# Four attention tiles in two early pairs, and a reordered drain, in a sparse-attention and routed-FFN kernel

## The chip, the core and the metric

The kernel runs as one program on one core of a Trainium2 chip. The core has five engines that matter here: PE (TensorE, matrix products and transpositions into PSUM), DVE (VectorE), ACT (ScalarE), POOL (GpSimd, which here issues indirect DMAs) and SP (SyncE, which here issues plain DMAs). Each runs its own instructions in program order and waits on semaphores for the others. The metric is the device time of one execution in microseconds (us).

## The reference

4096 tokens of width 512 pass through a layer norm, an attention with a sparse mask, a second layer norm, and a feed-forward layer with a light branch for all tokens and a heavy one for 512 routed tokens.

```python
q, k, v = y @ W_q.T + b_q, y @ W_k.T + b_k, y @ W_v.T + b_v       # y = layernorm(x)
z = scale * (q @ k.T) * adj                                       # 1 entry of adj in 1024 is set
attn = softmax(where(z == 0, -10000, z), axis=1)
x = x + relu(attn @ v)
...
s = einsum('bnd,d->bn', layernorm(x), routing_token)              # 50 steps of coordinate descent, top 512
x = x + ffn_light(layernorm(x)) + scatter(ffn_heavy(routed) at sel_idx)
```

A row of `adj` has some four set entries on average and at most 16, so the kernel gathers the listed rows of y for each token instead of forming the 4096 x 4096 scores.

## The kernel before

Three stages follow one another, with a barrier of all engines between them. `scan_and_project` reads `adj`, lists the set entries of each row and projects the queries (to 267 us of the trace). `attend_listed` is the sparse attention, the only stage whose code changes (267 to 645 us). `feed_forward` is the rest.

`attend_listed` works on 32 tiles (NT) of 128 tokens. Tokens are sorted by how many entries they have, so a tile u needs `K_OF[u]` gathered rows per token, its chunks: 160 in all, `CHUNK0[u]` being the first of tile u. `MEMBERS` gives the tiles' order in groups of four (GROUP); the second half takes the groups in reverse order. The work is a software pipeline that is written out by hand: every engine runs `for step in range(LAST_STEP)`, and `at(step, lag)` says which tile is due at a stage of that lag:

- step u: POOL gathers a piece of the chunks of u's group (`gather`, lines 864 and 851; the group's chunks are split evenly over its four steps, `PIECE0`), and DVE takes their dot products with the tile's queries (`dots`, line 1058). At steps 4 to 11 POOL also issues two `scatter_record` DMAs behind each piece.
- MIX (4): the softmax of a whole group at its first tile (DVE `maxima`, ACT `exps` at line 952, DVE `weights`); ACT writes one diagonal matrix of weights per chunk (`diagonals`, line 965); PE sums the gathered rows with them (`mix_rows`, line 903).
- TURN_MIX (5): ACT copies the mix out of PSUM (`leave_mix`), PE transposes it (`turn_mix`), ACT and DVE split it into fp16 halves (`high_mix`, `low_mix` at line 1090).
- VALUES (6): PE multiplies by W_v (`values`, line 921), ACT applies the ReLU (`leave_values`), DVE adds the residual (`residual`, line 1097) and takes the routing dot product (`routes`), ACT the squares; SP stores x1 (line 825).
- NORM (10): DVE computes scales for a group of four (`gains`, 16 small instructions), ACT normalises a tile (`norms`, line 1000). LEAVE_Y2 (11): PE transposes it (`turn_y2`, line 931), ACT and DVE split it (`high_y2` at line 1006, `low_y2` at line 1131), SP stores it (line 829).

Three waits matter below. SP issues nothing of this stage's stores before the load of the second half of the record table, which waits for the last of POOL's scatters; the buffer `y2_t` has two places, so `high_y2(u)` waits until the store of tile u-2 has landed; `norms(u)` waits until tile u-2 has been transposed:

```python
sp.wait_ge(rank_out, 16 * HALF)                  # SP, ahead of all stores
sp.dma_start(rk[:, HALF:NT, :]..., rank_halves[1]).then_inc(rk_in, 16)
...
wait(act, y2t_out[u % 2], 16 * (u // 2))         # high_y2(u)
wait(act, y2_full, u - 1)                        # norms(u)
wait(dve, x1_out[u % X1R], 16 * (u // X1R))      # residual(u), X1R = 5
```

Of the kernel before, what the change touches and what calls it, by code (L numbers as in the profile page):

```python
# [52 lines left out]
MEMBERS = ((8, 9, 10, 11), (2, 4, 6, 7), (1, 3, 5, 12), (0, 13, 14, 15))  # L53
# [673 lines left out]

def at(step, lag):

    return step - lag if 0 <= step - lag < NT else None  # L730
# [3 lines left out]
PIECE0 = [CHUNK0[u - u % GROUP] + u % GROUP * (CHUNK0[u - u % GROUP + GROUP] - CHUNK0[u - u % GROUP]) // GROUP for u in range(NT)]  # L734
# [23 lines left out]
def attend_listed(nc, keep, rtok, qytab, ranktab, nattab, x1tab, y2ttab, sem):  # L758
# [5 lines left out]
    with ExitStack() as ctx:  # L764
# [55 lines left out]
        with nc.Block() as block:  # L820
            @block.sync
            def _(sp):
                def store_x1(u):
                    sp.wait_ge(x1_ready, u + 1)
                    sp.dma_start(x1_tiles[u], x1[:, u % X1R]).then_inc(x1_out[u % X1R], 16)

                def store_y2t(u):
                    sp.wait_ge(y2_low, u + 1)
                    sp.dma_start(y2ttab[u], y2_t[:, u % 2].rearrange("p k e t -> p (k e t)")).then_inc(y2t_out[u % 2], 16)

                sp.dma_start(rt_row[:, :], rtok.partition_broadcast(P)).then_inc(const_in, 16)
                sp.wait_ge(rank_out, 16 * HALF)
                sp.dma_start(rk[:, HALF:NT, :].rearrange("p b n -> p (b n)"), rank_halves[1]).then_inc(rk_in, 16)
                for step in range(LAST_STEP):
                    if at(step, VALUES) is not None:
                        store_x1(step - VALUES)
# [46 lines left out]
            def _(pe):  # L883
# [4 lines left out]
                def turn_rest(g):  # L888
                    pe.wait_ge(rr_ready, g + 1)
                    wait(pe, rr_left, g)  # L890
                    for r in range(GROUP):
                        last = pe.transpose(rr_bank[:, r, :], rr[:, r, :], ident16[:, :])
                    last.then_inc(rr_full, 1)

                def mix_rows(u):
                    b = u % 2
                    if u % GROUP == 0:
                        turn_rest(u // GROUP)
# [6 lines left out]
                    pe.wait_ge(rr_left, u // GROUP + 1)  # L905
                    pe.matmul(u_bank[b][:, :], rr_t[:, u // GROUP % 2, u % GROUP, :], keep["ym"][:, :], start=False, stop=True,
# [27 lines left out]
                for step in range(LAST_STEP):  # L934
                    if at(step, VALUES) is not None:
                        values(step - VALUES)
                    if at(step, TURN_MIX) is not None:
                        turn_mix(step - TURN_MIX)
                    if at(step, TURN_Y2) is not None:
                        turn_y2(step - TURN_Y2)  # L940
                    if at(step, MIX) is not None:
                        mix_rows(step - MIX)
# [5 lines left out]
            def _(act):  # L948
                def exps(g):
                    mine = z[:, g * GROUP:(g + 1) * GROUP, :]  # L950
# [3 lines left out]
                def rest_rows(g):  # L954
                    act.wait_ge(rr_full, g + 1)
                    wait(act, mix_done, GROUP * (g - 1))
                    act.activation(rr_t[:, g % 2], rr_bank[:, :, :], ACT.Copy).then_inc(rr_left, 1)

                def diagonals(u):
                    act.wait_ge(w_ready, u // GROUP + 1)  # L960
# [47 lines left out]
                for step in range(LAST_STEP):  # L1008
                    if at(step, TURN_MIX) is not None:
                        leave_mix(step - TURN_MIX)  # L1010
                    if at(step, MIX) is not None and (step - MIX) % GROUP == 0:
                        exps((step - MIX) // GROUP)
                    if at(step, MIX) is not None:
                        diagonals(step - MIX)
                    if at(step, VALUES) is not None:
                        leave_values(step - VALUES)
                    if at(step, TURN_MIX) is not None:
                        high_mix(step - TURN_MIX)
# [8 lines left out]
                    if at(step, OWN) is not None:  # L1027
# [3 lines left out]
            def _(dve):  # L1031
# [19 lines left out]
                def dots(p):  # L1051
                    dve.wait_ge(y_in[p % QP], gathered(p))
                    wait(dve, routed, p - VALUES)
# [9 lines left out]
                def maxima(g):  # L1063
                    mine = slice(g * GROUP, (g + 1) * GROUP)
                    zg = z[:, mine, 0:MOST]
                    dve.wait_ge(dots_done, CHUNK0[GROUP * (g + 1)])
                    soften.step(dve.tensor_tensor(zg, zg, valid[:, mine, :], ALU.mult))
                    soften.step(dve.tensor_scalar(fill[:, :, :], zg, 0.0, MASKED, ALU.is_equal, ALU.mult))
                    soften.step(dve.tensor_tensor(zg, zg, fill[:, :, :], ALU.add))
                    soften.step(dve.tensor_reduce(top[:, :], z[:, mine, :], AX_X, ALU.max))  # L1070
                    dve.tensor_tensor(z[:, mine, :], z[:, mine, :], top[:, :].unsqueeze(2).broadcast_to([P, GROUP, MOST + 1]),
                                      ALU.subtract).then_inc(arg_ready, 1)

                def weights(g):
                    mine = slice(g * GROUP, (g + 1) * GROUP)
                    zg, one_e = z[:, mine, 0:MOST], z[:, mine, MOST:MOST + 1]
                    dve.wait_ge(e_ready, g + 1)
                    soften.step(dve.tensor_reduce(sum_e[:, :], zg, AX_X, ALU.add))
                    soften.step(dve.scalar_tensor_tensor(den[:, :], z[:, mine, MOST], float(N - MOST), sum_e[:, :], ALU.mult, ALU.add))
                    soften.step(dve.reciprocal(rden[:, :], den[:, :]))  # L1080
                    soften.step(dve.tensor_tensor(zg, zg, one_e.broadcast_to([P, GROUP, MOST]), ALU.subtract))
                    dve.tensor_tensor(zg, zg, rden[:, :].unsqueeze(2).broadcast_to([P, GROUP, MOST]), ALU.mult).then_inc(w_ready, 1)  # L1082
                    wait(dve, rr_full, g)
                    soften.step(dve.scalar_tensor_tensor(rest[:, :], z[:, mine, MOST], float(N), rden[:, :], ALU.mult, ALU.mult))
                    soften.step(dve.tensor_copy(rr[:, :, 0:2], rest[:, :].unsqueeze(2).broadcast_to([P, GROUP, 2])))
                    dve.tensor_tensor(rr[:, :, 2], rest[:, :], rr[:, :, 0], ALU.subtract).then_inc(rr_ready, 1)
# [15 lines left out]
                def routes(u):  # L1102
                    step = min(NT - 1, u + VALUES)
# [37 lines left out]
                for step in range(LAST_STEP):  # L1141
                    if at(step, MIX) is not None and (step - MIX) % GROUP == 0:
                        maxima((step - MIX) // GROUP)
                        if NG // 2 <= (step - MIX) // GROUP + 2 < NG:
                            choose((step - MIX) // GROUP + 2)
                        weights((step - MIX) // GROUP)
                    if at(step, 0) is not None:
                        dots(step)
# [7 lines left out]
                    if at(step, NORM) is not None and (step - NORM) % GROUP == 0:  # L1156
                        gains((step - NORM) // GROUP)
                    if at(step, VALUES) is not None:
                        residual(step - VALUES)
                    if at(step, TURN_MIX) is not None:  # L1160
                        low_mix(step - TURN_MIX)
                    if at(step, LEAVE_Y2) is not None:
                        low_y2(step - LEAVE_Y2)
                    if at(step, VALUES) is not None:
                        routes(step - VALUES)
# [908 lines left out]
```

## Time and profile before

| | us |
|---|---|
| median of 3 runs (lowest, highest) | 880.21 (875.55, 880.56) |
| the profiled execution, its own time | 879.01 |
| its span, first to last instruction | 877.3 |
| attention stage, start of the first and end of the last instruction of DVE | 267.8 to 641.6 |

The span is told in us from its start. In a row of the timeline stand the start, the duration, the engine, the line of the kernel, the operation, what is written from what, and a count where rows are merged; a bracket gives the engine's idle time just before and what ended it. PE's clock is given as a share of its full speed (1.0 is 2.4 GHz, 0.5 is 1.2 GHz). An SPq row is the time in which SP's queue issues a DMA, not its transfer.

### The profile page before, as it was taken

To read this page: it belongs to the slowest core of one execution; us is meant where nothing else is said; L and a number is where in the kernel's file an instruction comes from. 1 tells how busy PE (TensorE), PEld (TensorE's weight loads), DVE (VectorE), ACT (ScalarE), POOL (GpSimd) and SP (SyncE) were. 2 spreads that over 40 slices of the span, in tenths; PEclk is the share of its full clock that TensorE was granted. 3 is DMA by queue.
4 is the path that set the end of the run, shared out by engine and by line. 5 is a ranking of instruction groups with operands and counts; after the bars stand their busy time and mean duration, and the time that the engine had idled before them with its cause. 6 is when DMAs were issued, how large, how long until landed. Compare 5 with 4: busy or idle time off the path is not lost. (4 is left out here: it accounts for less than half of the span.)

```text
span 877.3 us, 10487 instructions
## 1 busy us (share of the span) xinstructions
PE 672.3 (77%) x3209; PEld 324.2 (37%) x3209; DVE 575.4 (66%) x1686; ACT 467.0 (53%) x719; POOL 432.8 (49%) x422
## 2 busy tenths in 40 slices
PE   5667566756870267869997989999549989699896
PEld 2323233333330123324443434444225545244342
DVE  4897785778975545468858598764525489657500
ACT  3778697966890134436747366767527570027300
POOL 2245467578625777777767477573100034441000
PEclk9867888979795587989998999999859998899999
DMA  9999999999965655589988588711258757762000
GB/s 339 398 410 400 343 353 392 413 365 411 374 239 179 212 182 176 175 269 274 272 260 267 185 278 270 242 51 73 96 193 289 247 170 247 237 212 91 1 24 25
DMA packets 82822, 211.22 MB, mean 241 GB/s; under 512 B 13125, under 2 KB 14149, under 8 KB 82761
## 3 DMA queue, kind: packets, MB, share of 16 engines
q1 hardware_dynamic: 59784, 139.60, 43.2%
q0 software_dynamic: 22976, 70.90, 26.3%
q8 instruction: 28, 0.46, 0.2%
q14 instruction: 34, 0.27, 0.1%
HBM read 166.85 MB, written 43.61 MB: 240 GB/s over the span
## 5 line engine op out<-in xcount | busy, mean ns | idle before, releaser
L864 POOL DMA_INDIRECT y_src<-qytab,idx x160 | 164.8, 1030 | 56.7 <-issue 47.2
L452 DVE FIND_INDEX8 raw<-ones,adj_sb 128x8 uint32<-128x1032 f32 x128 | 154.5, 1225 | 0.0
L903 PE MATMUL u_bank<-y_src,diag 128*128 128x512 f32 x320 | 147.7, 610 | 3.4 <-ACT diag L965 3.4
L1058 DVE CUSTOM_DVE_ANT_0 dot_junk<-own_src,y_src,rk 128x512 f32<-128x512 f32 x160 | 110.5, 750 | 53.4 <-DMA y_src<-qytab,idx 51.6
L564 ACT ACTIVATE counted_junk<-adj_sb 128x4096 f16<-128x4096 uint32 x32 | 115.9, 3621 | 14.6 <-DMA adj_sb<-in_adj 14.6
L921 PE MATMUL o_bank<-wv,mix_t 128*128 128x512 f16 x384 | 100.4, 418 | 29.6 <-DVE mix_t L1090 29.6
L687 PE MATMUL ps_q<-m_hl,y_t 128*128 128x512 f16 x384 | 103.8, 410 | 12.6 <-ACT q L581 6.6
L903 PEld LDWEIGHTS u_bank<-y_src,diag 128*128 128x128 f32 x320 | 59.9, 195 | 68.4 <-issue 67.8
L386 POOL TENSOR_SCALAR y<-xg,mv,rstd 128x512 f32<-128x512 f32 x32 | 66.5, 2078 | 31.8 <-DMA qytab<-y 27.7
L1615 POOL DMA_INDIRECT out<-res,tok x32 | 31.9, 995 | 97.1 <-DVE res L1678 95.0
L667 PE MATMUL ps_t<-ident,y_rows 128*128 128x128 f16 x256 | 23.9, 249 | 62.8 <-POOL y_rows L391 62.7
L921 PEld LDWEIGHTS o_bank<-wv,mix_t 128*128 128x128 f16 x384 | 37.5, 105 | 82.8 <-DVE mix_t L1090 32.1
L391 POOL TENSOR_TENSOR y_rows<-y,y_rows 128x512 f16<-128x512 f32 x32 | 37.1, 1159 | 46.6 <-ACT y_rows L570 46.6
L1097 DVE CUSTOM_DVE_ANT_0 x<-val,x_tok 128x512 f32<-128x512 f32 x32 | 22.2, 694 | 55.7 <-ACT val L989 51.6
L965 ACT ACTIVATE diag<-ident,z 128x128 f32<-128x128 f32 x160 | 49.9, 389 | 12.0 <-DVE z L1082 12.0
L575 ACT ACTIVATE y_t<-ps_t 128x1024 f16<-128x1024 f16 x32 | 32.8, 1026 | 39.5 <-PE ps_t L667 39.4
L2005 PE MATMUL ps_h<-res,w1l_hl 128*128 128x512 f16 x192 | 50.3, 387 | 2.4 <-DMA res<-y2ttab 2.4
L2022 PE MATMUL ps_o<-w2l_hl,g_hl 128*128 128x512 f16 x192 | 51.9, 394 | 0.0
L851 POOL DMA_INDIRECT own_src<-qytab,tok x32 | 33.3, 1040 | 37.2 <-POOLq L84 15.4
L878 POOL DMA_INDIRECT nattab<-shares,tok x32 | 32.4, 1011 | 37.7 <-DVE shares L1126 28.6
L687 PEld LDWEIGHTS ps_q<-m_hl,y_t 128*128 128x128 f16 x384 | 31.5, 101 | 41.1 <-issue 17.2
L994 ACT ACTIVATE square_junk<-x,mean_neg 128x512 f32<-128x512 f32 x32 | 23.0, 720 | 43.6 <-DVE mean_neg L1100 43.4
(339 smaller groups left out, 1222.8 us busy)
## 6 DMA issues: line engine op xcount, KB each, us to landing
adj_sb<-in_adj SPq DMA_DIRECT2D x32, 2048.0 KB, 11.7
xg<-in_x SPq DMA_DIRECT2D x8, 1024.0 KB, 13.4
qytab<-y SPq DMA_DIRECT2D x32, 256.0 KB, 11.2
qytab<-q SPq DMA_DIRECT2D x32, 256.0 KB, 11.1
x1tab<-x SPq DMA_DIRECT2D x32, 256.0 KB, 4.5
y2ttab<-y_t SPq DMA_DIRECT2D x32, 256.0 KB, 3.9
res<-y2ttab SPq DMA_DIRECT2D x8, 1024.0 KB, 5.6
res<-x1tab SPq DMA_DIRECT2D x8, 1024.0 KB, 6.1
```

Source lines behind the costliest of these rows:

```text
L386: pool.tensor_scalar(y32[:, t % 4], xg[:, g % 2, s], mv[:, g % 2, s, 0:1], rstd[:, g % 2, s:s + 1], ALU.subtract, ALU.mult).then_inc(y_rea ...
L391: pool.tensor_tensor(y_rows[:, t % 3, 1, :], y32[:, t % 4], y_rows[:, t % 3, 0, :], ALU.subtract).then_inc(rows_low, 1)
L452: last = dve.max_index(raw[:, t // GROUP % 2, t % GROUP, r * FIRST:(r + 1) * FIRST], ones8[:, :], adj_sb[:, t % ADJ, r, :])
L564: act.activation(counted_junk[:, :].rearrange("p (r j) -> p r j", r=SEGS), adj_sb[:, t % ADJ, :, 0:SEG].bitcast(U32), ACT.Sign, accum_out= ...
L687: pe.matmul(ps_q[t % 2][:, :], y_t[:, t % 3, e, c, :], m_hl[:, c, f, :], start=(c == 0 and e + f == 0), stop=False, skip_group_check=True)
L864: pool.indirect_dma_start(out=y_src[:, c % RING, :], out_offset=None, in_=qy_rows, in_offset=bass.IndirectOffsetOnAxis(ap=idx[:, u, n:n + ...
L903: pe.matmul(u_bank[b][:, :], diag[:, (CHUNK0[u] + n) % DIAGS, :], y_src[:, (CHUNK0[u] + n) % RING, :], start=(n == 0), stop=False, skip_gr ...
L921: pe.matmul(o_bank[u % 2][:, :], mix_t[:, u % 2, k, e, :], keep["wv"][:, k, f, :], start=(k == 0 and e + f == 0), stop=False)
L965: ins = act.activation(diag[:, (CHUNK0[u] + n) % DIAGS, :], keep["ident"][:, :], ACT.Copy, scale=z[:, u, n:n + 1])
L1058: dve.tensor_tensor_reduce(out=dot_junk[:, c % JUNK], in0=own_src[:, u % QR, 0], in1=y_src[:, c % RING], scale=1.0, scalar=rk[:, TILES[u], ...
L2005: last = pe.matmul(ps_h[2 * (g % 2) + c][:, :], w1l_sb[:, e, k, c * P:(c + 1) * P], y_in_t[g % 2][:, :, k, f, :], start=(k == 0 and e + f ...
L2022: last = pe.matmul(ps_o[t % 2][:, :], g_hl[:, g, e, c, s * P:(s + 1) * P], w2l_sb[:, f, c, :], start=False, stop=(c == HIDDEN - 1 and e == 1))
```

## The change

Four things change. The first four tiles (3, 3, 4 and 4 chunks instead of 4, 4, 3 and 3; the last four likewise) are softmaxed in two pairs (`SOFT`, `SOFT_OF`) instead of as one group. All their stages from MIX on run two steps sooner (`EARLY`), so the first pair's softmax stands at step 2 and the second's at step 4; the gathers, the dot products and `own_rows` stay at their steps, and all stages of tiles 4 to 31 stay at theirs. What was written as `step - lag` is now looked up, with nothing due at a stage in the two steps between tiles 3 and 4. And from step 37 on ACT normalises a tile ahead of the split of the tile before (`drained`).

```diff
-MEMBERS = ((8, 9, 10, 11), (2, 4, 6, 7), (1, 3, 5, 12), (0, 13, 14, 15))
+MEMBERS = ((10, 11, 8, 9), (2, 4, 6, 7), (1, 3, 5, 12), (0, 13, 14, 15))
...
+SOFT = [(0, 2), (2, 2)] + [(u, GROUP) for u in range(GROUP, NT, GROUP)]
+SOFT_OF = [i for i, (_, n) in enumerate(SOFT) for _ in range(n)]
+EARLY = [2 if u < GROUP else 0 for u in range(NT)]
...
 def at(step, lag):
-    return step - lag if 0 <= step - lag < NT else None
+    return next((u for u in range(NT) if u - EARLY[u] + lag == step), None)
+def soft_at(step):
+    return next((i for i, (u, _) in enumerate(SOFT) if u == at(step, MIX)), None)
...
                 def exps(g):
-                    mine = z[:, g * GROUP:(g + 1) * GROUP, :]
+                    mine = z[:, SOFT[g][0]:sum(SOFT[g]), :]
...
                     if at(step, LEAVE_Y2) is not None:
-                        store_y2t(step - LEAVE_Y2)
+                        store_y2t(at(step, LEAVE_Y2))
...
-                    if at(step, MIX) is not None and (step - MIX) % GROUP == 0:
-                        rest_rows((step - MIX) // GROUP)
+                    if soft_at(step) is not None:
+                        rest_rows(soft_at(step))
+                    drained = step >= NT + TURN_MIX
+                    if at(step, NORM) is not None and drained:
+                        norms(at(step, NORM))
                     if at(step, LEAVE_Y2) is not None:
-                        high_y2(step - LEAVE_Y2)
+                        high_y2(at(step, LEAVE_Y2))
                     if at(step, VALUES) is not None:
-                        squares(step - VALUES)
-                    if at(step, NORM) is not None:
-                        norms(step - NORM)
+                        squares(at(step, VALUES))
+                    if at(step, NORM) is not None and not drained:
+                        norms(at(step, NORM))
...
                 for step in range(LAST_STEP):
-                    if at(step, MIX) is not None and (step - MIX) % GROUP == 0:
-                        maxima((step - MIX) // GROUP)
...
+                    if soft_at(step) is not None:
+                        maxima(soft_at(step))
...
-                    if at(step, 0) is not None:
+                    if step < NT:
                         dots(step)
```

How this moves instructions is shown at three places. SP's queue, from the load of the record table on, before:

```order
L833 DMA rk<-ranktab 128x576
L825 DMA x1tab<-x 128x512 x6
L829 DMA y2ttab<-y_t 128x1024
L825 DMA x1tab<-x 128x512
L829 DMA y2ttab<-y_t 128x1024
```

and after the change:

```order
L843 DMA rk<-ranktab 128x576
L835 DMA x1tab<-x 128x512 x4
L839 DMA y2ttab<-y_t 128x1024
L835 DMA x1tab<-x 128x512
L839 DMA y2ttab<-y_t 128x1024
L835 DMA x1tab<-x 128x512
L839 DMA y2ttab<-y_t 128x1024
```

The first store of `y2_t`, tile 0's, moves from behind the sixth store of x1 to behind the fourth, and tile 1's from behind the seventh to behind the fifth.

ACT, from `leave_mix(6)` at step 11 to the diagonals of tile 8 at step 12, before:

```order
L979 ACTIVATE mix<-u_bank0 128x512
L965 ACTIVATE diag<-ident,z 128x128 x4
L989 ACTIVATE val<-o_bank1 128x512
L984 ACTIVATE mix_t<-t_bank 128x4x128
L1006 ACTIVATE y2_t<-y2_bank0 128x4x128
L994 ACTIVATE square_junk,sum_sq<-x1,mean_neg 128x512
L1000 ACTIVATE y2<-x1,shift,alpha 128x512
L973 ACTIVATE x_tok<-own_src,rk 128x512
L979 ACTIVATE mix<-u_bank1 128x512
L952 ACTIVATE z<-z 128x68
L965 ACTIVATE diag<-ident,z 128x128 x8
```

and after:

```order
L990 ACTIVATE mix<-u_bank0 128x512
L976 ACTIVATE diag<-ident,z 128x128 x4
L1000 ACTIVATE val<-o_bank1 128x512
L995 ACTIVATE mix_t<-t_bank 128x4x128
L1017 ACTIVATE y2_t<-y2_bank0 128x4x128
L1005 ACTIVATE square_junk,sum_sq<-x1,mean_neg 128x512
L1011 ACTIVATE y2<-x1,shift,alpha 128x512
L984 ACTIVATE x_tok<-own_src,rk 128x512
L990 ACTIVATE mix<-u_bank1 128x512
L963 ACTIVATE z<-z 128x68
L976 ACTIVATE diag<-ident,z 128x128 x8
```

The rows read alike, but the `y2_t` of `y2_bank0` is tile 0's before and tile 2's after, the third of its kind; tile 2's is the first that waits for a store of `y2_t`.

ACT in the drain, from `norms(27)` on, before:

```order
L1000 ACTIVATE y2<-x1,shift,alpha 128x512
L1006 ACTIVATE y2_t<-y2_bank1 128x4x128
L1000 ACTIVATE y2<-x1,shift,alpha 128x512
L1006 ACTIVATE y2_t<-y2_bank0 128x4x128
L1000 ACTIVATE y2<-x1,shift,alpha 128x512
L1006 ACTIVATE y2_t<-y2_bank1 128x4x128
L1000 ACTIVATE y2<-x1,shift,alpha 128x512
L1006 ACTIVATE y2_t<-y2_bank0 128x4x128
```

and from `norms(28)` on, after:

```order
L1011 ACTIVATE y2<-x1,shift,alpha 128x512
L1017 ACTIVATE y2_t<-y2_bank1 128x4x128
L1011 ACTIVATE y2<-x1,shift,alpha 128x512
L1017 ACTIVATE y2_t<-y2_bank0 128x4x128
L1011 ACTIVATE y2<-x1,shift,alpha 128x512
L1017 ACTIVATE y2_t<-y2_bank1 128x4x128
L1011 ACTIVATE y2<-x1,shift,alpha 128x512
L1017 ACTIVATE y2_t<-y2_bank0 128x4x128
L1017 ACTIVATE y2_t<-y2_bank1 128x4x128
```

Each tile's `y2` now stands ahead of the `y2_t` of the tile before, and two splits stand in a row at the end.

## Rows read from the trace of the kernel before

**Rows 1.** Instructions on the gathered rows, 268 to 383 us, and the longest idle

```profile
L864 POOL DMA_INDIRECT y_src<-qytab,idx x58: 942/948/1487, 269.9 to 377.7; - x58
...
  DMA y_src<-qytab,idx: 51.0, 11
```

**Rows 2.** Windows: us; busy PE, PEld, DVE, ACT, POOL (count); clock; DMA

```profile
268.00:382.00 114.00, 63.53 (x195) 27.14 (x196) 60.28 (x202) 34.30 (x81) 87.32 (x87) 0.75 0.64 194
...
397.00:434.00 37.00, 36.22 (x141) 17.27 (x140) 31.95 (x111) 25.01 (x59) 28.56 (x28) 1.00 0.94 279
```

**Rows 3.** Timeline, 380 to 400 us: start, us, engine, instruction, idle before it

```profile
380.43 0.98 POOL L136 DMA_INDIRECT ranktab<-rec,rank_i  x1 [0.30 <-issue]
...
382.62 0.32 SPq L833 DMA_DIRECT2D rk<-ranktab  x1
...
382.99 6.85 SPq L825 DMA_DIRECT2D x1tab<-x  x6
...
388.78 0.69 DVE L1097 CUSTOM_DVE_ANT_0 x<-val,x_tok 128x512 f32<-128x512 f32 x1 [2.71 <-DMA x1tab<-x]
...
390.18 0.68 DVE L1131 TENSOR_TENSOR y_t<-y_bank,y_t 128x512 f16<-128x512 f32 x1
...
390.32 5.30 PE L921 MATMUL o_bank<-wv,mix_t 128*128 128x512 f16 x12 [5.25 <-DVE mix_t L1090]
...
392.65 0.26 ACT L952 ACTIVATE z<-z 128x68 f32<-128x68 f32 x1 [0.24 <-DVE z L1071]
...
395.15 2.45 ACT L965 ACTIVATE diag<-ident,z 128x128 f32<-128x128 f32 x8 [2.24 <-DVE z L1082]
...
397.32 2.84 PE L903 MATMUL u_bank<-y_src,diag 128*128 128x512 f32 x6
```

**Rows 4.** One line's instructions: the fifth store of that burst and its landing

```profile
L825 SPq DMA_DIRECT2D x1tab<-x x1: 476/476/476, 385.5 to 385.5; - x1
...
DMA to landing us min/median/max: 8.3/8.3/8.3
```

**Rows 5.** Timeline, PE: the mix of 16, 16, 4 and 4 chunks

```profile
434.38 13.97 PE L903 MATMUL u_bank<-y_src,diag 128*128 128x512 f32 x32 [1.16 <-ACT diag L965]
...
476.98 15.67 PE L903 MATMUL u_bank<-y_src,diag 128*128 128x512 f32 x32 [1.68 <-ACT diag L965]
...
302.28 6.26 PE L903 MATMUL u_bank<-y_src,diag 128*128 128x512 f32 x8
...
599.38 3.60 PE L903 MATMUL u_bank<-y_src,diag 128*128 128x512 f32 x8
```

**Rows 6.** Timeline, 407 to 418 us: a transposition, a dot product, a residual

```profile
407.96 0.60 PE L931 MATMUL y_bank<-ident,y 128*128 128x128 f32 x4
...
411.23 0.75 DVE L1058 CUSTOM_DVE_ANT_0 dot_junk<-own_src,y_src,rk 128x512 f32<-128x512 f32 x1 [0.19 <-DMA y_src<-qytab,idx]
...
417.93 0.69 DVE L1097 CUSTOM_DVE_ANT_0 x<-val,x_tok 128x512 f32<-128x512 f32 x1
```

**Rows 7.** Timeline, 630 to 641 us: the drain

```profile
630.78 0.81 ACT L1000 ACTIVATE y<-x,shift,alpha 128x512 f32<-128x512 f32 x1 [1.43 <-DVE shift L1125]
...
631.64 1.11 PE L931 MATMUL y_bank<-ident,y 128*128 128x128 f32 x4 [2.93 <-ACT y L1000]
...
632.79 0.60 ACT L1006 ACTIVATE y_t<-y_bank 128x512 f16<-128x512 f32 x1 [1.21 <-PE y_bank L931]
...
633.29 0.80 ACT L1000 ACTIVATE y<-x,shift,alpha 128x512 f32<-128x512 f32 x1
...
640.93 0.69 DVE L1131 TENSOR_TENSOR y_t<-y_bank,y_t 128x512 f16<-128x512 f32 x1 [1.81 <-ACT y_t L1006]
```

**Rows 8.** One line's instructions in the drain: the stores of y2_t

```profile
L829 SPq DMA_DIRECT2D y2ttab<-y_t x6: 332/332/333, 626.9 to 641.7; - x6
...
DMA to landing us min/median/max: 2.0/2.0/2.1
```

**Rows 9.** The page, DMA issues

```profile
y2ttab<-y_t SPq DMA_DIRECT2D x32, 256.0 KB, 3.9
```

More of the change, by code:

```diff
@@ L890, in turn_rest @@
                     wait(pe, rr_left, g)
-                    for r in range(GROUP):
+                    for r in range(SOFT[g][1]):
                         last = pe.transpose(rr_bank[:, r, :], rr[:, r, :], ident16[:, :])
@@ L1052, in dots @@
                     dve.wait_ge(y_in[p % QP], gathered(p))
-                    wait(dve, routed, p - VALUES)
+                    wait(dve, routed, sum(u - EARLY[u] + VALUES < p for u in range(NT)))
                     for c in piece(p):
@@ L1077, in weights @@
                     dve.wait_ge(e_ready, g + 1)
[L1078 to L1082, printed above, removed]
+                    soften.step(dve.tensor_reduce(sum_e[:, 0:n], zg, AX_X, ALU.add))
@@ L1102, in routes @@
                 def routes(u):
-                    step = min(NT - 1, u + VALUES)
+                    step = min(NT - 1, u - EARLY[u] + VALUES)
                     wait(dve, dots_done, PIECE0[step + 1])
@@ L1141, in _ @@
                 for step in range(LAST_STEP):
-                    if at(step, MIX) is not None and (step - MIX) % GROUP == 0:
-                        maxima((step - MIX) // GROUP)
-                        if NG // 2 <= (step - MIX) // GROUP + 2 < NG:
-                            choose((step - MIX) // GROUP + 2)
-                        weights((step - MIX) // GROUP)
-                    if at(step, 0) is not None:
+                    if soft_at(step) is not None:
+                        maxima(soft_at(step))
+                        if NG // 2 <= at(step, MIX) // GROUP + 2 < NG:
+                            choose(at(step, MIX) // GROUP + 2)
+                        weights(soft_at(step))
+                    if step < NT:
                         dots(step)
@@ L1155, in _ @@
                         dve.tensor_copy(keep["overflow"][:, :], over_bank).then_inc(filed, 1)
-                    if at(step, NORM) is not None and (step - NORM) % GROUP == 0:
-                        gains((step - NORM) // GROUP)
+                    if at(step, NORM) is not None and at(step, NORM) % GROUP == 0:
+                        gains(at(step, NORM) // GROUP)
                     if at(step, VALUES) is not None:
-                        residual(step - VALUES)
+                        residual(at(step, VALUES))
                     if at(step, TURN_MIX) is not None:
-                        low_mix(step - TURN_MIX)
+                        low_mix(at(step, TURN_MIX))
                     if at(step, LEAVE_Y2) is not None:
-                        low_y2(step - LEAVE_Y2)
+                        low_y2(at(step, LEAVE_Y2))
                     if at(step, VALUES) is not None:
-                        routes(step - VALUES)
+                        routes(at(step, VALUES))
 class LoopChain:
```

65 lines of the change are left out of this document (36 added, 29 removed).

## The prediction

> **What bounds the kernel now.** I read the attention stage alone, since no instruction of the other two changes, and looked for what each part of it waits for. Up to about 383 us it is POOL. In the 114 us from 268 on POOL is busy in 87 DMAs, one per 1.31 us [rows 2], and between two of them stands only 0.30 us of issue, with no wait for another engine [rows 3]; the gathers take 0.94 to 1.49 us each [rows 1]. DVE in that stretch is idle for 51.0 us in 11 waits for gathered rows [rows 1]. PE's 63.5 and ACT's 34.3 busy us of 114 [rows 2] say that neither sets the pace. The reader is to see here that the stage begins with its slowest resource already at work, and that the first softmax is not what POOL waits for.
>
> From 397 to 434 the picture turns: PE is busy for 36.2 of 37 us at the full clock and DVE for 32.0 [rows 2], and a tile takes (434.38 - 397.32) / 4 = 9.3 us [rows 3, 5]. So whatever makes the first mix of tile 8 earlier or later (397.32) goes on to the end of the stage, unless the steps behind it become shorter.
>
> The change of regime, 380 to 397, is a chain worth reading row by row [rows 3]. POOL's last scatter is issued at 380.43. SP has stood since the start of the stage at the load that waits for it; it goes at 382.62, and six stores of x1 that had piled up go behind it from 382.99 on. DVE's residual of tile 5 starts at 388.78, released by the first of these stores. Behind it come tile 0's split on DVE (390.18), the softmax of tiles 8 to 11 (exponent on ACT at 392.65), the diagonals (395.15) and the mix (397.32). In the drain the chain is simple: normalise, transpose, split, and the next tile again after 633.29 - 630.78 = 2.5 us [rows 7].
>
> **The first four tiles.** Moved are all stages of four tiles from the softmax on: their mixes (14 chunks), 16 transpositions and 13 products of values each way, five ACT and four DVE instructions per tile beside the diagonals, a group of 16 small ones (`gains`), and eight stores on SP. Two softmaxes of two tiles instead of one of four add 13 small DVE instructions of some 0.2 us and one exponent of 0.26 [rows 3], 3 us in all. I cost this at nothing, because POOL's sequence of DMAs has the same length and DVE's 51 us of idle time [rows 1] cover it; without this cover it would be 3 us. For the same reason I give no gain to the earlier start: the dot products of step 11 wait for the same gathers as before, at the same time, and those of tiles 4 to 11 too. The x1 stores move ahead in SP's program, but not in time, since SP cannot pass the load at 382.62.
>
> **A wait that the move creates.** Here lies the main cost. `high_y2(2)` must wait until tile 0's `y2_t` has been stored. Before, it stood at step 13, long after that store. Now it stands at step 11, which ACT reaches at about 382, and tile 0's store sits in SP's queue behind the record load and four x1 stores. It takes the place of the fifth of them, which was issued at 385.5 and landed 8.3 us later [rows 4], so ACT is held until 393.9. Queued behind it on ACT are the squares of tile 5, a normalisation, `own_rows(9)`, `leave_mix(7)`, the softmax's exponent and the diagonals of tile 8. DVE waits for it too: its split, which started at 390.18, would start 0.6 after 393.9, at 394.5, 4.3 us later. From there the old distances apply [rows 3]: exponent 2.5 later at 397.0, diagonals at 399.5, half of the eight (2.45 / 2 = 1.2) at 400.7, mix at 400.8 instead of 397.32. That is **+3.5**; the 0.8 less than 4.3 is slack that the mix had, because before the product at 390.32 took 5.3 us and PE came to it late. Bounds: nothing, if the store lands before 389, up to 4.6 if it lands one store later (some 1.1 us).
>
> For how long a store takes there is a page. The Trainium skill, "DMA: Bandwidth & Descriptors", section "Latency and other measured facts", puts the fixed cost of a DMA at about 2 us, less under light load. In the drain the trace agrees (2.0 to 2.1 us [rows 8]); in the burst it does not (8.3 [rows 4]). By the page's figure the store would land at about 388, the wait would cost nothing, and the sum would be that of the first rival.
>
> PE now stands idle in short pieces between 396 and 400.8. What that does to its clock I take from two mixes of 16 chunks: behind a wait of 1.16 us one took 13.97, behind 1.68 us the other took 15.67 [rows 5]. I take the difference, **+1.7**, because the waits here are of that size or longer; the bounds are 0 and a mix at the half clock throughout, by the mixes of 4 chunks 2 x (6.26 - 3.60) = 5.3 [rows 5].
>
> **What is then spared.** Steps 13 and 14 lose tiles 2 and 3 in the last stage: a transposition (0.60 on PE [rows 6]) and a split (0.68 on DVE [rows 3]) each. At step 13 I count the split's 0.6; at step 14 DVE's residual comes without an idle time (417.93 [rows 6]), but the values that it reads come hardly earlier, and I count 0.4. Together **-1.0**, with bounds 0 and -1.4. The gathers allow it only if step 12 has come later: at 411.23 a dot product already waits 0.19 us for its row [rows 6].
>
> **The last four tiles** have the same 14 chunks in another order; PE is full there, so its sum counts and not the order: nothing, as long as PE stays full.
>
> **The drain.** Normalising ahead of the split before takes the transposition (1.1) out of ACT's loop. It would go from 2.5 to 0.8 + 0.5 = 1.3 us a tile [rows 7], and over three tiles save 3.7. But the wait for the store of two tiles before then ends last. The new order also puts `norms(27)` ahead of the split of tile 26, which holds the routing product and thus the scales by 0.4 us, and the split of tile 27 behind `norms(28)`. So: `norms(28)` at 630.8 + 0.4 = 631.2; split of 27 at 631.9, both halves done 1.3 later at 633.2; its store lands 2.05 later [rows 8] at 635.25; tile 29 is split by 636.6, stored by 638.65; tile 31 is split by 640.0. Before it was 640.93 + 0.69 = 641.6 [rows 7]. That is **-1.6**. Bounds: -3.7 if no store holds it; +2.1 if a store takes the median of all, 3.9 [rows 9], because then 633.2 + 2 x (3.9 + 1.35) = 643.7.
>
> **The sum.** 3.5 + 1.7 - 1.0 - 1.6 = +2.6 on the profiled execution's own 879.0, which gives **881.6 us**. That execution lies 1.2 under the median of the three runs and well inside their spread of 5 us (875.55 to 880.56). This spread is also why a difference within 1% (8.8 us) cannot be told from no change.
>
> **Rivals.**
>
> *The new wait is hidden.* Should tile 0's store land by 389, DVE would not notice it, since its residual waits until 388.78 anyway. Then only step 14's 0.4 and the drain's 1.6 remain: 877.0. For it speaks that the first x1 store had landed by 388.8; against it that four stores stand ahead and that the fifth took 8.3 us. Chance 0.20.
>
> *Slower: PE's clock.* If PE's idle pieces between 396 and 400.8 leave it at 1.2 GHz for the whole mix of tile 8, the price there is 5.3 and not 1.7: 885.2, and with the store 1.1 later 886.3. [...] For it speaks that the product at 390.32, behind 5.25 us of idle time, took 5.3 us; against it that this product then runs for five us right up to the gap. Chance 0.14.
>
> *The whole pipeline moves.* If the first softmax, and not the gathers, set the start, everything behind would come two steps of 9.3 us sooner, and the drain's 1.6 with it: 858.8. The condition is an idle POOL, and it has none before 383. Chance 0.04.
>
> That the change does not do what it says is no case: the order of the instructions shows the pairs, the moved stages and the drain's exchange.
>
> **How the numbers follow.** The forecast has 0.60, the rivals 0.20, 0.14 and 0.04; 0.02 is left for what I do not see. The range reaches from the hidden wait to the slower clock, each with about a microsecond and a half, less than the spread of the runs: 875.5 to 886.0. Faster by over 1% (under 871.4) is only the third rival: 0.04. Slower by over 1% (over 889.0) would need the bound of each cost at once: 0.03. Within 1%: 0.93.
>
> **What would show it.** In the changed kernel the last scatter should still be issued at about 380, the dot products of step 11 still begin at 382 behind a wait for rows, and the tiles 0 to 3 be mixed from about 287 on. ACT should stand idle from about 382 until a landing at about 394, ended by a store of `y2_t`; the mix of tile 8 should start near 401, that of tile 12 near 438. The drain should show splits of even and odd tiles in pairs, the later ones released by stores, and the last split end about 9 us after the scales. I am wrong if ACT is not held there, if POOL has gaps before 383, or if the mix of tile 8 comes before 397.

## The result and the profile after

The changed kernel takes **881.29 us** (median of 15 runs, 877.53 to 887.15) against 876.18 (15 runs, 871.78 to 884.07) for the kernel before on the same chip: a ratio of **1.0051, 95% interval 1.0026 to 1.0076**, or +4.5 us (2.3 to 6.7). The profiled execution of after took 880.31 with a span of 878.6. Its attention stage begins 1.95 us later than before: the first VectorE instruction of the stage (L110) starts at 269.76, and at 267.81 before. The stage ahead is not part of the change, so times are compared below after taking off these 1.95, or counted from that instruction ("stage time"). Line numbers of `attend_listed` are 10 to 16 higher than before.

The instructions on gathered rows, 270 to 385 us, answer to [rows 1]; two windows answer to [rows 2].

```profile
L874 POOL DMA_INDIRECT y_src<-qytab,idx x59: 942/948/1425, 271.8 to 384.1; - x59
...
  DVE dot_junk L1072: 46.3, 11
```

```profile
270.00:384.00 114.00, 68.14 (x210) 29.85 (x210) 64.41 (x219) 36.90 (x86) 87.14 (x87) 0.80 0.64 194
401.00:439.00 38.00, 36.70 (x129) 16.79 (x129) 31.78 (x111) 23.60 (x58) 29.19 (x28) 0.96 0.90 253
```

POOL does the same 87 DMAs in 114 us, and DVE still waits eleven times for rows, only 46.3 us instead of 51.0, with 4.1 us more work in the window (64.41 busy for 60.28). The early start has moved work into DVE's waits and has not shortened POOL's sequence: the last scatter is issued at stage time 111.7 (112.6 before, 111.1 to 113.7 in the runs below). Then comes the place where the rows must differ, in the timeline of 380 to 402 us, which answers to [rows 3]:

```profile
381.48 0.98 POOL L136 DMA_INDIRECT ranktab<-rec,rank_i  x1 [0.30 <-issue]
383.67 0.32 SPq L843 DMA_DIRECT2D rk<-ranktab  x1
384.04 2.63 SPq L835 DMA_DIRECT2D x1tab<-x  x4
386.72 0.48 SPq L839 DMA_DIRECT2D y2ttab<-y_t  x1
389.63 0.69 DVE L1113 CUSTOM_DVE_ANT_0 x<-val,x_tok 128x512 f32<-128x512 f32 x1 [2.50 <-DMA x1tab<-x]
394.12 0.60 ACT L1017 ACTIVATE y_t<-y_bank 128x512 f16<-128x512 f32 x1 [13.75 <-DMA y2ttab<-y_t]
394.75 0.69 DVE L1147 TENSOR_TENSOR y_t<-y_bank,y_t 128x512 f16<-128x512 f32 x1 [3.63 <-ACT y_t L1017]
397.23 0.26 ACT L963 ACTIVATE z<-z 128x68 f32<-128x68 f32 x1
399.73 2.44 ACT L976 ACTIVATE diag<-ident,z 128x128 f32<-128x128 f32 x8 [2.25 <-DVE z L1098]
```

ACT stands still for 13.75 us in front of the high half of tile 2 and is released by a store of `y2_t`: tile 0's, which SP issued at 386.72 behind the load and four stores of x1. Most of these 13.75 us ACT would have waited for the residual of tile 5 anyway (9.96 us in the run e3 below, where the store holds nothing); what costs is the part that reaches beyond the residual. Its own landing, in the view of one line, answers to [rows 4]:

```profile
L839 SPq DMA_DIRECT2D y2ttab<-y_t x1: 484/484/484, 386.7 to 386.7; - x1
...
DMA to landing us min/median/max: 7.3/7.3/7.3
```

The mixes of tiles 8, 12 and 16 in the timeline of PE answer to [rows 5]:

```profile
401.15 8.80 PE L914 MATMUL u_bank<-y_src,diag 128*128 128x512 f32 x16 [0.52 <-ACT diag L976]
...
438.99 13.97 PE L914 MATMUL u_bank<-y_src,diag 128*128 128x512 f32 x32 [1.15 <-ACT diag L976]
...
481.58 13.97 PE L914 MATMUL u_bank<-y_src,diag 128*128 128x512 f32 x32 [1.68 <-ACT diag L976]
```

The first ten us of tile 8's mix, in windows of before and of after (the column behind the five engines is PE's granted clock):

```profile
397.32:407.32 10.00, 10.00 (x32) 4.25 (x31) 8.46 (x25) 6.75 (x16) 7.59 (x8) 1.00 0.86 205
```

```profile
401.15:411.15 10.00, 10.00 (x22) 4.07 (x23) 9.21 (x27) 5.29 (x14) 7.87 (x8) 0.83 0.94 184
```

Tile 8's 16 matmuls take 8.80 us, part of them at 1.2 GHz (the mean clock of the ten us is 0.83); before they took 7.13 at 2.4 GHz throughout (1.00). Ahead of them PE had done no more than three short groups of transpositions (0.66, 0.60 and 0.40 us) since the product of values that ended at 396.0.

Last, the drain, which answers to [rows 7]: tiles 28 to 31 in the timeline, and the last wait.

```profile
634.07 0.81 ACT L1011 ACTIVATE y<-x,shift,alpha 128x512 f32<-128x512 f32 x1 [3.88 <-DVE shift L1141]
634.79 0.57 ACT L1017 ACTIVATE y_t<-y_bank 128x512 f16<-128x512 f32 x1
635.26 0.80 ACT L1011 ACTIVATE y<-x,shift,alpha 128x512 f32<-128x512 f32 x1
...
642.08 0.60 ACT L1017 ACTIVATE y_t<-y_bank 128x512 f16<-128x512 f32 x1 [1.58 <-DMA y2ttab<-y_t]
642.71 0.69 DVE L1147 TENSOR_TENSOR y_t<-y_bank,y_t 128x512 f16<-128x512 f32 x1 [1.49 <-ACT y_t L1017]
```

The splits come in pairs, the last is released by a store (the stores take 2.0 to 2.4 us to landing here), and the last split ends 16.0 us behind the last product of values, 17.1 before. But the stage is not over with it. The stage's last line (L820 before, L830 after) is where each engine drains and then meets the others; its sequencer rows, before and after:

```profile
L820 POOLq DRAIN  x1: 6822/6822/6822, 637.2 to 637.2; - x1
...
L820 SPq DRAIN  x1: 7/7/7, 643.9 to 643.9; - x1
```

```profile
L830 POOLq DRAIN  x1: 6822/6822/6822, 640.5 to 640.5; - x1
...
L830 SPq DRAIN  x1: 7/7/7, 645.7 to 645.7; - x1
```

Before, POOL ended at 637.2 + 6.82 = 644.0 and SP, which waits for the last store, at 643.9: a tie. After, SP comes at 645.7 and POOL at 647.3. The last store sets nothing any more. POOL has to scatter the last four shares, which come from the scales, and to wait for them to land, before its drain of 6.82 us begins. The first of these scatters, and the first instruction of the next stage:

```profile
634.38 0.96 POOL L888 DMA_INDIRECT nattab<-shares,tok  x1 [21.95 <-DVE shares L1142]
...
649.37 0.20 POOL L1648 MEMSET eighths<- 128x128 f32 x1 [10.20 <-POOLq L84]
```

From the first of these shares to the next stage's first POOL instruction it is 14.99 us; before it was 646.07 - 631.09 = 14.98.

### The profile page after: what moved, and what is told of

It is laid out like the page before. It is cut to its first block and busy times, and to the rows that moved or that the text cites. A ratio compares the mean times of both kernels' runs of the same rounds, so it can differ in the third digit from the quotient of the medians.

```text
span 878.6 us, 10503 instructions
## 1 busy us (share of the span) xinstructions
PE 671.3 (76%) x3209; PEld 324.2 (37%) x3209; DVE 581.0 (66%) x1699; ACT 467.0 (53%) x721; POOL 434.0 (49%) x422
## 5 line engine op out<-in xcount | busy, mean ns | idle before, releaser
L1072 DVE CUSTOM_DVE_ANT_0 dot_junk<-own_src,y_src,rk 128x512 f32<-128x512 f32 x160 | 110.4, 749 | 48.3 <-DMA y_src<-qytab,idx 46.3
L932 PE MATMUL o_bank<-wv,mix_t 128*128 128x512 f16 x384 | 96.1, 404 | 31.2 <-DVE mix_t L1106 31.0
L990 ACT ACTIVATE mix<-u_bank 128x512 f32<-128x512 f32 x32 | 18.9, 590 | 50.6 <-PE u_bank L917 50.6
```

Of the source, the lines that this page charges most:

```text
L932: pe.matmul(o_bank[u % 2][:, :], mix_t[:, u % 2, k, e, :], keep["wv"][:, k, f, :], start=(k == 0 and e + f == 0), stop=False)
L1072: dve.tensor_tensor_reduce(out=dot_junk[:, c % JUNK], in0=own_src[:, u % QR, 0], in1=y_src[:, c % RING], scale=1.0, scalar=rk[:, TILES[u], ...
```

## Experiments

The theories are named in the expectations. **A**: the loss is ACT held by tile 0's store, and the drain's order gains nothing because POOL sets the stage's end. **B**: SP's last store sets the end, so the drain gains 1.2 to 1.6 us. **C**: the moved work, the fifth softmax group or the drain's order costs by itself. **D**: the early tiles are worth nothing, and a third place for `y2_t` gains anywhere. The runs, against the kernel before on the same chip; "tile 8" is the start of its first mix in stage time, "end" that of the next stage's first POOL instruction, both of one profiled execution. Measured against before, these ends differ from the times by up to 4 us (g0), so they show where time goes within a trace, while the ratios decide which kernel is faster:

| run | ratio (95%) | us | tile 8 | end |
|---|---|---|---|---|
| kernel before | 1 | | 129.51 | 378.26 |
| changed kernel | 1.0051 (1.0026 to 1.0076) | +4.5 | 131.40 | 379.62 |
| e1: before + drain | 0.9999 (0.9973 to 1.0026) | -0.1 | 129.02 | 378.24 |
| e2: after - drain | 1.0058 (1.0033 to 1.0083) | +5.1 | 132.87 | 380.72 |
| e3: after, three places | 0.9973 (0.9947 to 0.9999) | -2.4 | 129.38 | 376.76 |
| g0: before, three places | 1.0015 (0.9989 to 1.0040) | +1.3 | 128.42 | 375.49 |
| e8: after, pairs late, - drain | 1.0008 (0.9980 to 1.0035) | +0.7 | 129.39 | 378.19 |
| e4: after, stores first | 1.0005 (0.9983 to 1.0028) | +0.4 | 125.89 | 374.93 |
| e5: before, stores first | 1.0030 (1.0010 to 1.0051) | +2.6 | 124.26 | 377.54 |
| f1: after, shares' wait on SP | 1.0038 (1.0018 to 1.0057) | +3.3 | 132.82 | 379.76 |
| f5: before + drain, shares' wait on SP | 0.9979 (0.9953 to 1.0004) | -1.8 | 129.69 | 377.67 |
| f3: e4, shares' wait on SP | 0.9992 (0.9968 to 1.0016) | -0.7 | 125.27 | 374.88 |
| g1: e3, shares' wait on SP | 0.9978 (0.9954 to 1.0002) | -1.9 | 128.91 | 374.17 |
| g2: f5, three places | 0.9995 (0.9974 to 1.0016) | -0.4 | 128.50 | 376.00 |

**The drain alone (e1) and the change without it (e2).** In e1 the kernel before gets the drain's order; in e2 the changed kernel loses it. The edit of e2:

```diff
-                    drained = step >= NT + TURN_MIX
+                    drained = False
```

> The kernel before with the drain's new order alone. Theory A (in the drain POOL comes last: the scatter of the last group's shares and then a DRAIN instruction of 6.8 us set the barrier, and the scales come 0.4 later in the new order): the last split ends 1.2 us nearer to the last product of values (15.9 us behind it instead of 17.1), but the next stage starts no sooner, 0 to 0.4 us later: 0.0 to +0.4 us. Theory B (SP's last store sets the barrier, as the prediction had it): -1.2 to -1.6 us. The interval of the ratio cannot part these; the order of the barrier's last arrivals can.

> The changed kernel without the drain's new order: the early pairs alone. Theory A (the wait of ACT for the store of tile 0's y2_t costs all, the drain nothing): the time of the changed kernel within 0.5 us, so 4 to 5 us over the kernel before; ACT idle until about 394 as there, the mix of tile 8 some 3 us later than before when counted from the start of the stage. Theory B (the drain gains 1.2 to 1.6): that much slower than the changed kernel. Theory C (the drain's order is what costs): the time of the kernel before.

e1 measured nothing (-0.1, -2.4 to +2.3), e2 +5.1 (2.9 to 7.3) beside the change's +4.5. These intervals cannot part A from B; the trace can. In e1's trace the last split ends 1.86 us sooner in stage time, and the next stage begins at 378.24 instead of 378.26. The rows of its last line show why:

```profile
L820 POOLq DRAIN  x1: 6822/6822/6822, 638.4 to 638.4; - x1
...
L820 SPq DRAIN  x1: 7/7/7, 643.2 to 643.2; - x1
```

SP is ready 2.0 us ahead of POOL's 645.2. B falls: the drain gains nothing. Nor can it be the loss, since e2 keeps the loss without the new order.

**Three places for `y2_t` (e3), and the same on the kernel before (g0).** The wait of tile 2 for tile 0's store falls away, since it has a place of its own; the ring of gathered rows gives up one chunk for it.

```diff
-RING = 41
+RING = 40
...
-        y2_t = sb("y2_t", [P, 2, KC, 2, P], F16)
+        y2_t = sb("y2_t", [P, 3, KC, 2, P], F16)
...
-                    wait(act, y2t_out[u % 2], 16 * (u // 2))
+                    wait(act, y2t_out[u % 3], 16 * (u // 3))
...
```

> The changed kernel with three places for y2_t instead of two, and the ring of gathered rows one chunk shorter (40 instead of 41) to make room; SP's order is untouched. Theory A (the held store is the loss): the high half of the third y2 tile no longer waits for the store of tile 0, so ScalarE has no idle time of over 2 us ended by a y2_t store at step 11, the mix of tile 8 begins about 129.0 to 129.5 us after the stage's first VectorE instruction (131.4 in the changed kernel, 129.5 in the kernel before), and the time is the kernel before's +0 to +1.5 us. Theory C (the moved work costs by itself): tile 8 still begins at about 131 and the time stays +4 to +5 us over the kernel before. The three last-store waits of SP end at the same place as with two; no gain is expected at the stage's end from either theory.

> The kernel before with three places for y2_t and the ring one chunk shorter, nothing else: the control for the run of the changed kernel with three places, which came out at 0.9973. Theory A (the third place only takes away a wait that the early pairs made): here no ScalarE instruction waits for a y2_t store at step 11, so the time is the kernel before's, 0 +- 1 us, with the mix of tile 8 at 129 to 130 us after the stage's first VectorE instruction. Rival D (the third place or the shorter ring gains by itself): -2 us or more here as well, and the early pairs are worth nothing.

e3: -2.4 (-4.6 to -0.1), some 7 us better than the change, and better than A's 0 to +1.5. In its timeline the high half of tile 2 starts at 379.59, without a wait, and tile 8 is mixed at the full clock:

```profile
379.59 0.58 ACT L1017 ACTIVATE y_t<-y_bank 128x512 f16<-128x512 f32 x1
...
397.79 7.13 PE L914 MATMUL u_bank<-y_src,diag 128*128 128x512 f32 x16
...
433.98 13.97 PE L914 MATMUL u_bank<-y_src,diag 128*128 128x512 f32 x32 [1.17 <-ACT diag L976]
```

From tile 8 to tile 12 it is 36.19 us, against 37.06 before and 37.84 after. At tile 12, e3 is 3.66 us ahead of the changed kernel in stage time, and the two stay 3.65 apart until the last mix; so the traces show about half of the 7 us. Against before, e3's profiled stage ends 1.5 us sooner: 0.1 by tile 8, 0.9 up to tile 12 and 1.7 by the mix of tile 16, which took 13.97 and not 15.67, less 0.4 from the drain's order and 0.8 because its last shares were waited for longer (15.77 us from the first share to the next stage, not 14.98). The control g0 gained nothing in the times (+1.3, -1.0 to +3.5), near A's 0 +- 1, so by the times the third place does not gain by itself, and D falls for it. But g0's profiled stage ends 2.8 us sooner than before's, 1.1 by tile 8 and again 1.7 by the mix of tile 16: that part of e3's trace is not owed to the early tiles.

**The pairs at their old steps (e8).** The fifth softmax group and the new order of tiles stay, no tile is early, and the drain is as before.

```diff
-EARLY = [2 if u < GROUP else 0 for u in range(NT)]
+EARLY = [0 for u in range(NT)]
...
-                    drained = step >= NT + TURN_MIX
+                    drained = False
```

> The changed kernel with the pairs of tiles softmaxed as two pairs but at their old steps (no tile two steps sooner), and the drain in its old order. Theory A (only the early start moves the store that holds ScalarE): tile 8 at 129 to 130 us after the stage's first VectorE instruction, no wait of over 2 us for a y2_t store at step 11, and the time the kernel before's 0 to +1 us (nine VectorE instructions of a fifth softmax group under POOL's gathers cost nothing). Theory C (the new order of tiles or the fifth group costs by itself): +3 us or more.

+0.7 (-1.8 to +3.1), tile 8 at 129.39, no wait for a store at step 11: A's figures, with C's +3 at the edge of the interval. (The fifth group has 13 VectorE instructions, not the expectation's nine.) Together with e3, which keeps the early tiles, the group and the drain and has no loss, C falls: only the early start brings the loss, and by e3 it does so through the wait for the store.

**SP's stores first (e4, e5).** SP's wait for the last scatter and its load of records move from the head of its program to its step 10, so that the early tiles' stores are not held behind them.

```diff
-                sp.wait_ge(rank_out, 16 * HALF)
-                sp.dma_start(rk[:, HALF:NT, :].rearrange("p b n -> p (b n)"), rank_halves[1]).then_inc(rk_in, 16)
                 for step in range(LAST_STEP):
+                    if step == 10:
+                        sp.wait_ge(rank_out, 16 * HALF)
+                        sp.dma_start(rk[:, HALF:NT, :].rearrange("p b n -> p (b n)"), rank_halves[1]).then_inc(rk_in, 16)
```

> The changed kernel with SP's wait for the last scatter and its record load put behind the first four stores of x1 and the first of y2_t (at step 10), so that these leave when they are ready. Theory A (the held store is what costs): ACT does not stand still at step 11, the residual of tile 5 does not wait, the mix of tile 8 comes some 6 us earlier than in the changed kernel; but at step 14 the dot products wait for gathers again, so that the time is that of the kernel before within 1 us, 4 to 5 us under the changed kernel. Theory C (the moved work and the 13 more DVE instructions cost by themselves): no more than 1 us under the changed kernel. If no gather waits at step 14: 3 us under the kernel before.

> The kernel before with the same move of SP's wait behind the early stores. The residual of tile 5 then does not wait its 2.7 us. Theory A (POOL's gathers hold the dot products up to step 14, 411 us): the 2.7 us turn into waits for gathered rows at steps 13 and 14, the time stays within 0.6 us of the kernel before. Rival (from 383 us on the gathers have a lead): -2.7 us.

e4: +0.4 (-1.5 to +2.5), so the loss is gone here too, by another way. Its tile 8 comes 5.5 us sooner than in the changed kernel, but not all of that stays. A new wait for gathered rows appears on DVE, in e4 and in e5:

```profile
411.31 0.75 DVE L1073 CUSTOM_DVE_ANT_0 dot_junk<-own_src,y_src,rk 128x512 f32<-128x512 f32 x1 [4.26 <-DMA y_src<-qytab,idx]
```

```profile
411.00 0.75 DVE L1059 CUSTOM_DVE_ANT_0 dot_junk<-own_src,y_src,rk 128x512 f32<-128x512 f32 x1 [3.92 <-DMA y_src<-qytab,idx]
```

Tile 8 to tile 12 takes 38.67 us in e4. So in these two traces the gathers are the bound past 383 us too, once the stores no longer hold the steps behind them. e5 was 2.6 us (0.9 to 4.5) slower than before, outside what either theory gave, although its profiled stage is 0.7 shorter; why is open. So is why e4's profiled stage ends 3.3 us sooner than before's (1.7 of it in the mix of tile 16) and its times do not: its profiled execution was the fastest of its runs, but f3's, which was not, ends there too (374.88, with its shares' wait on SP and a slow mix of tile 16).

**The wait for the last shares on SP (f1, f5).** POOL goes from its last issue straight into its drain; SP does the waiting.

```diff
+                sp.wait_ge(nat_out, 16 * NT)
                 for r in range(2):
                     sp.wait_ge(y2t_out[r], 16 * len(range(r, NT, 2)))
...
-                pool.wait_ge(nat_out, 16 * NT)
```

> The changed kernel with the wait for the landing of the last shares moved from POOL to SP, so that POOL goes from its last issue straight into its DRAIN. Theory A (POOL's end is the last of the barrier: shares issued, landing waited for, then a DRAIN of 6.83 us): POOL's DRAIN begins about 1.2 to 1.6 us sooner after the scales than 6.1 us (370.74 against 364.63 in the changed kernel), the next stage begins with SP's end, 1.2 to 1.6 us sooner, and the time is the kernel before's +3.0 to +3.5 us where the changed kernel had +4.5. Rival (the DRAIN itself lasts until the shares have landed): the DRAIN becomes longer by what its start gains, the next stage does not move, and the time stays +4.5 us. Theory B (SP's last store was the barrier already): also no move.

> The kernel before with two edits alone: the drain's order of the change, and the wait for the last shares moved from POOL to SP. Theory A: with the drain's order alone the time did not move (ratio 0.9999) since POOL's DRAIN ended the stage as before, although SP's end came 1.9 us sooner; with POOL's DRAIN freed from the landing both come sooner, POOL's at about 375.0 and SP's at 374.2 after the stage's first VectorE instruction (376.2 and 376.1 in the kernel before), the next stage 1.1 to 1.3 us sooner, and the time -1.2 us against the kernel before. Rival (the DRAIN itself lasts until the shares have landed): the time is the kernel before's, 0 +- 0.5 us.

f1: +3.3 (1.6 to 5.0), f5: -1.8 (-4.1 to +0.4), both nearer to A than to the rival, but both intervals hold the rival's figure too. The traces decide. f5's last line and its shares:

```profile
L820 POOLq DRAIN  x1: 11862/11862/11862, 632.0 to 632.0; - x1
...
L820 SPq DRAIN  x1: 7/7/7, 643.2 to 643.2; - x1
```

```profile
632.25 0.97 POOL L879 DMA_INDIRECT nattab<-shares,tok  x1 [20.98 <-DVE shares L1128]
...
645.93 0.20 POOL L1634 MEMSET eighths<- 128x128 f32 x1 [8.89 <-POOLq L84]
```

The drain is now recorded from ahead of the first share on, for 11.86 us, and so longer, as the rival had it. But its end comes sooner: the next stage begins 13.68 us behind the first share, not 14.98 (13.67 in f1), and the rival falls. In both forms the drain ends some 6.8 us behind the last thing POOL had to do: before, that was the landing of the shares, here it is the last share itself, which ends at 637.0. POOL's end, 643.9, is still the last, not SP's as f1's expectation had it. f5's whole stage ends only 0.6 sooner than before's, where A had 1.1 to 1.3, because its last mix comes 0.3 later and the drain's order costs its 0.4.

**Two repairs together (f3, g1, g2).** f3 is e4, g1 is e3, and g2 is the kernel before with the drain's order and three places, each with the shares' wait on SP.

> The changed kernel with both repairs: SP's wait for the first half's ranks stands in its loop at step 10, so that the early tiles' stores are not held, and the wait for the last shares moved from POOL to SP. With the first repair alone the ratio was 1.0005. Theory A: the two add, so the time is the kernel before's -0.5 to -1.5 us, tile 8 mixed at about 126 us after the stage's first VectorE instruction and the next stage beginning 1.2 us sooner after the scales than with the first repair alone. Rival (the DRAIN itself lasts until the shares have landed): the kernel before's +0 to +0.9 us, as with the first repair alone.

> The changed kernel with three places for y2_t and the wait for the last shares moved from POOL to SP; SP's stores stay where they were. Three places alone gave 0.9973 (-2.4 us), and the shares' wait 1.2 us on the changed kernel. If the two add (theory A): -3.5 us, -3 to -4.5, with the next stage 13.7 us after the first of the last four shares' DMAs instead of 15.0 to 15.8. If the drain is bound by something else once POOL's end is sooner: -2.4 us again.

> The kernel before with the drain's order, three places for y2_t and the shares' wait on SP: the run before of this call without the early pairs, so the difference of the two is what the early pairs are worth once nothing holds them. Theory A: the same two steps give -1.2 to -1.8 us as without the third place, and the early pairs are worth the 1 us of waits that they spare at steps 13 and 14, so this kernel is 1 to 2 us behind the one with them. Rival D (the early pairs are worth nothing, the third place gains): equal to it within 0.5 us.

f3 -0.7, g1 -1.9, g2 -0.4. In all three the next stage begins 13.66 or 13.67 us behind the shares. In the times the shares' wait is worth 1.2 (after to f1), 1.7 (e1 to f5) and 1.1 (e4 to f3), but nothing from e3 to g1 (0.5 slower), where A said that the two add; all of this lies inside intervals 4 us wide. g1 lies 1.5 ahead of g2, where A said 1 to 2, and their traces agree: tile 8 to tile 12 takes 36.17 and 37.33. But g2 itself missed A's -1.2 to -1.8, and the times alone do not settle what the early pairs are worth. The best versions are e3, the only one whose interval ends below 1 (at 0.9999, one of twelve runs), and g1 and f5; they are not told apart, and f5 has no early tile at all.

## Why the prediction was right

It gave 881.6 us, the median is 881.29, and it named the main cost and its place. That the two times all but agree is luck: the difference to before was larger than its +2.6, namely +4.5 (2.3 to 6.7), while the runs of before lay at 876.2, lower than the profiled 879.0 from which the sum started, and the two errors cancel. Step by step:

- **No gain from the early start: right.** With the stage's later start taken off, tile 0 is mixed at 286.7 (302.3 before [rows 5]), but tile 4 at 345.4 (346.6), and the dot products of step 11 begin at 381.05 (381.94) behind 5.69 us of waiting for rows; the 0.9 is that of the last scatter.
- **The held store, +3.5: right in mechanism, a little too large.** ACT was to be released at 393.9. With the stage's later start taken off, it was released at 392.2 in the profile of after, where the store took 7.3 us and not 8.3, and at 393.6 in e2 and in f1, which keep the same wait (14.63 and 13.72 us long). Tile 8 came 1.9, 3.4 and 3.3 later than before, 2.9 on average. Taking the wait away (e3), the store's lateness away (e4) or the early start away (e8) each took the loss away.
- **PE's clock, +1.7: right in size, but not for the reason given.** 8.80 - 7.13 = 1.67 for tile 8's mix, in all three traces with the wait, and none of it in e3. The sum had taken the figure from the mix of tile 16, as what a wait of 1.68 us does; in after the mix of tile 16 stood behind the same 1.68 and took 13.97. So the size is luck in part. The bound for a mix wholly at 1.2 GHz, 5.3, and with it the slower rival's price, was too small: the 6.26 us of tile 0's mix, from which it came, had a mean clock of 0.59. Twice the 7.13 of the mix at 2.4 GHz gives an estimate of +7.1.
- **Spared at steps 13 and 14, -1.0: right.** From tile 8 to tile 12, 36.19 in e3 against 37.06 before is -0.9. After's 37.84 is that plus the clock's 1.67.
- **The drain, -1.6: the step that failed.** The splits did come sooner behind the last product of values (by 1.1 in after, 1.5 in e1), paired and the last held by stores as foreseen. But the step took the last split, with SP's store behind it, for the stage's end, and POOL's drain ends at the same time as that store: a tie in the trace of before, which the step did not look at. The saving now lies beside POOL's 15 us behind the scales, and the scales' delay of 0.4, which the step counted on the splits' path alone, is what remains: from the last product of values to the first share it is 6.93 us in after, 6.54 before. So the term is +0.4 and not -1.6.

With that the sum is 2.9 + 1.7 - 0.9 + 0.4 = +4.1, and +4.5 was measured. One thing stays open. The profiled execution of after ends only 1.36 later in stage time, by rows: 1.9 + 1.7 - 0.9 + 0.4, less 1.7 because its mix of tile 16 took 13.97 where that of before took 15.67 [rows 5]. Windows of before and of after over these two mixes, and of before over tile 0's, show PE's clock at 0.89, 1.00 and 0.59:

```profile
476.98:492.65 15.67, 15.67 (x33) 6.64 (x33) 8.10 (x23) 6.22 (x16) 8.36 (x8) 0.89 0.72 235
```

```profile
481.58:495.55 13.97, 13.97 (x33) 6.04 (x33) 8.10 (x23) 6.22 (x16) 8.36 (x8) 1.00 0.81 263
```

```profile
302.28:308.54 6.26, 6.26 (x10) 2.45 (x9) 2.95 (x10) 1.41 (x3) 4.74 (x6) 0.59 0.59 181
```

So in before part of tile 16's mix ran at 1.2 GHz, in after none of it, both behind 1.68 us of waiting. The five kernels with neither early tiles nor a third place (before, e1, e5, e8, f5) all have the slow mix in their one profile; of the nine others only f3 has it. So the change may have a part in it. If it has, the sum is +2.4, at the lower end of the measured interval; if the two values only alternate from one execution to the next, it is +4.1. One profile of each kernel cannot tell.

Of the rivals, the hidden wait fell by ACT's release 4.5 us behind the residual's start (394.12 and 389.63), the whole half-clock mix by 8.80, and the moved pipeline by the unmoved last scatter.

## What to carry to other kernels

Work that starts earlier also asks for its buffers back earlier: look up what frees each buffer at the new step, and what that release is queued behind; here one more place for a tile took away a loss of 4.5 us (e3 measured -2.4, -4.6 to -0.1, and that this is a gain of the early tiles is not shown). Before counting a saving at a stage's end, list for every engine when it reaches the barrier: shortening one side of a tie gives back nothing. And where POOL has sent its last transfers, let another engine wait for them to land: here the next stage came 1.3 us sooner in the traces.

## What was not expected of the hardware

- POOL's drain behind its last indirect DMAs takes 6.82 us in each of the traces where POOL has waited for their landing first, and 11.85 to 11.86, from ahead of them on, where it has not; either way it ends some 6.8 us behind what POOL did last, the wait for the landing or the last DMA, and in the second case the next stage comes 1.3 us sooner (2.1 from e3 to g1).
- A store of 256 KB that landed 2.0 us after its issue in the quiet drain took 7.3 us as the sixth transfer of a burst (7.8 to 8.5 in f1 and e2).
